# Row maxima of the attention scores: two PSUM banks in one tile, two token blocks in one VectorE operation

### What is the reference?

```python
xn  = layer_norm(layernorm(x), g_x, b_x)
q   = (xn @ w_q)                      # 16 heads of 32
k,v = split(layer_norm(ctx) @ w_kv)
attn = einsum('bhqd,bhkd->bhqk', q, k) * SCALE
attn = where(mask == 0, -1e9, attn)
attn = softmax(attn)                  # needs the maximum of each row of 128 keys
x = x + tanh(g_xattn) * ((attn @ v) @ w_proj + b_proj)
x = x + tanh(g_ffn) * ffn(layernorm(x))   # 512 -> 2048 -> 512, SiLU, dequantised weights
```

### What was edited?

The two banks become one PSUM tile of two banks. One VectorE operation reduces both banks, 2 x 512 scores for each token, to 2 x 4 maxima, and it waits for both products of the pair; the semaphore counts pairs instead of blocks. TensorE's products of blocks 2 and 3 wait for the whole first pair. The transposes and the copy use the second bank as before.

```diff
-        ps_max = [psum("ps_max0"), psum("ps_max1")]
+        ps_pair = scope.enter_context(nc.psum_tensor("ps_max", [P, 2, 512], F32))
+        ps_max = [ps_pair[:, n, :] for n in range(2)]
...
                 for t in tiles:
-                    after(pe, max_taken, TT * v + t - 1)
+                    after(pe, max_taken, TT // 2 * v + t // 2)
                     if t == 1:
                         after(pe, max_row_ready, v)
-                    nc.tensor.matmul(ps_max[t % 2][:, :], q_hi[k % 2][:, t * P:(t + 1) * P],
+                    nc.tensor.matmul(ps_max[t % 2], q_hi[k % 2][:, t * P:(t + 1) * P],
...
             def turn_maxima(i, k):
                 v = PER * i + k
-                after(pe, max_taken, TT * (v + 1))
+                after(pe, max_taken, TT // 2 * (v + 1))
...
             def take_max(i, k, tiles):
                 v = PER * i + k
                 after(dve, max_turned, v - 1)
-                for t in tiles:
-                    after(dve, max_done, TT * v + t + 1)
-                    nc.vector.reduce_max(maxima[k % 2][:, t, :], ps_max[t % 2][:, :].rearrange("p (j n) -> p j n", j=HG),
-                                         AX.X).then_inc(max_taken, 1)
+                after(dve, max_done, TT * v + tiles[1] + 1)
+                nc.vector.reduce_max(maxima[k % 2][:, tiles[0]:tiles[1] + 1, :],
+                                     ps_pair[:, :, :].rearrange("p t (j n) -> p t j n", j=HG), AX.X).then_inc(max_taken, 1)
```

More of the change, by code:

```diff
@@ L540, in turn_maxima @@
                 v = PER * i + k
-                after(pe, max_taken, TT * (v + 1))
+                after(pe, max_taken, TT // 2 * (v + 1))
                 for t in range(TT):
-                    last = nc.tensor.transpose(ps_max[1][0:HG, t * P:(t + 1) * P], maxima[k % 2][:, t, :], ident[:, :])
+                    last = nc.tensor.transpose(ps_pair[0:HG, 1, t * P:(t + 1) * P], maxima[k % 2][:, t, :], ident[:, :])
                 last.then_inc(max_turned, 1)
@@ L735, in take_maxima @@
                 after(act, max_packed[k % 2], 16 * HG * before_in_slot(i, k))
-                nc.scalar.copy(max_row[k % 2][:, :], ps_max[1][0:HG, :]).then_inc(max_row_ready, 1)
+                nc.scalar.copy(max_row[k % 2][:, :], ps_pair[0:HG, 1, :]).then_inc(max_row_ready, 1)
             def outputs_hi(i, k):
```

### Where does the old version spend its time?

How to read it: one execution, slowest core, us unless ns; L and a number is a source line. 1 busy time by engine, 2 the same in 40 slices (tenths; PEclk the granted TensorE clock), 3 DMA queues, 4 the chain that set the end, 5 groups by cost and what they waited for, 6 DMA issues and landing times.

```text
span 1150.9 us, 15594 instructions
## 1 busy us (share of the span) xinstructions
PE 1082.7 (94%) x5433; PEld 841.0 (73%) x5433; DVE 634.4 (55%) x1045; ACT 390.1 (34%) x614; POOL 337.1 (29%) x338
## 2 busy tenths in 40 slices
PE   4777999999999878999999999999999999999998
PEld 3444666667666556888888888888888888888887
DVE  5667787887887658765335335335235335335212
ACT  3467667677676623331121121121111111111110
POOL 4545576675675432202102102102102002012000
PEclk9889999999999999999999999999999999999999
DMA  7575666756756558602002001000100100200000
GB/s 260 135 204 149 184 172 200 218 158 200 201 161 189 171 179 297 196 1 73 1 1 74 1 1 39 35 1 36 36 0 18 55 0 1 73 1 1 38 1 37
DMA packets 61178, 109.20 MB, mean 95 GB/s; under 512 B 9368, under 2 KB 10560, under 8 KB 60608
## 3 DMA queue, kind: packets, MB, share of 16 engines
q1 hardware_dynamic: 58632, 104.11, 29.8%
q10 hardware_dynamic: 2488, 4.34, 1.2%
HBM read 72.51 MB, written 33.55 MB: 92 GB/s over the span
## 4 chain that ended last, share of the span: by engine, by line
PE 61%; DVE 1%; issue 0%; ACT 0%; DVEq 0%
PE ps_z L1265 10%; PE ps_z L1267 10%; PE ps_z L1266 10%; PE ps_y L219 10%; PE ps_y L220 10%; PE ps_y L221 10%; PE ps_h L1279 1%; DVE x_in L1385 0%; DVE x L1348 0%; DVE y_hi L1325 0%; DVE w_lo L177 0%; DVE w_f L171 0%; ACT w_hi L162 0%; DVE y_lo L1327 0%; DVEq L47 0%
## 5 line engine op out<-in xcount | busy, mean ns | idle before, releaser
L1325 DVE CAST y_hi<-y_f 128x512 fp32r<-128x512 f32 x128 | 63.2, 494 | 378.9 <-ACT y_f L1300 378.9
L1300 ACT ACTIVATE y_f<-ps_y,cols 128x512 f32<-128x512 f32 x128 | 88.2, 689 | 538.8 <-PE ps_y L221 538.6
L1265 PE MATMUL ps_z<-w_hi,y_hi 128*128 128x512 f32 x512 | 202.5, 395 | 3.2 <-DVE w_lo L177 3.2
L219 PE MATMUL ps_y<-xt_hi,w_hi 128*128 128x512 f32 x512 | 199.5, 390 | 1.5 <-PEq L256 1.5
L1267 PE MATMUL ps_z<-w_hi,y_lo 128*128 128x512 f32 x512 | 200.1, 391 | 0.0
L1266 PE MATMUL ps_z<-w_lo,y_hi 128*128 128x512 f32 x512 | 199.6, 390 | 0.0
L221 PE MATMUL ps_y<-xt_hi,w_lo 128*128 128x512 f32 x512 | 199.3, 389 | 0.0
L220 PE MATMUL ps_y<-xt_lo,w_hi 128*128 128x512 f32 x512 | 199.2, 389 | 0.0
L1265 PEld LDWEIGHTS ps_z<-w_hi,y_hi 128*128 128x128 f32 x512 | 96.4, 188 | 22.6 <-DVE w_lo L177 3.6
L219 PEld LDWEIGHTS ps_y<-xt_hi,w_hi 128*128 128x128 f32 x512 | 96.2, 188 | 21.9 <-issue 1.9
L1267 PEld LDWEIGHTS ps_z<-w_hi,y_lo 128*128 128x128 f32 x512 | 96.4, 188 | 20.6
(11 more groups left out here) (164 smaller groups left out, 1608.3 us busy)
## 6 DMA issues: line engine op xcount, KB each, us to landing
q_pack<-q_dram SPq DMA_DIRECT2D x96, 256.0 KB, 4.0
x_in<-in_x SPq DMA_DIRECT2D x8, 1024.0 KB, 7.3
q_dram<-q_hi SPq DMA_DIRECT2D x32, 256.0 KB, 3.0
q_dram<-q_lo SPq DMA_DIRECT2D x32, 256.0 KB, 3.1
x_dram<-x_out SPq DMA_DIRECT2D x32, 256.0 KB, 4.2
x_res<-in_x SPq DMA_DIRECT2D x30, 256.0 KB, 3.9
q_raw<-in_L_ffn_fc_q SPq DMA_DIRECT2D x6, 1024.0 KB, 18.0
s_raw<-in_L_ffn_fc_scales SPq DMA_DIRECT2D x6, 1024.0 KB, 17.2
```

What stands on the lines that cost most here:

```text
L219: nc.tensor.matmul(out, s_hi, m_hi, start=(k == 0), stop=False)
L1265: nc.tensor.matmul(ps_z[t][:, :], hi, w2_hi[:, f, :], start=(f == 0), stop=False)
L1300: nc.scalar.activation(y_f[f % 2][:, :], ps_y[f % 2][:, :], ACT.Silu, bias=b1_c[:, f:f + 1]).then_inc(y_f_ready, 1)
```

### What were the times without the change?

| what | value |
|---|---|
| median of 3 runs | 1156.13 us (1150.67 to 1157.17) |
| the profiled execution: its time, its span | 1152.72 us, 1150.9 us |
| TensorE busy | 1082.7 us (94%) |
| VectorE busy | 634.4 us (55%) |
| ScalarE busy | 390.1 us (34%) |
| GpSimd busy | 337.1 us (29%) |
| reductions to maxima on VectorE | 128 operations, 81.9 us |

### What was expected?

The prediction took TensorE's program order to set the time of the attention. A loss of 0.1 us in each of 32 units, 3 us, with the feed-forward untouched, led to 1158 us, range 1152 to 1163 us.

### Faster or slower?

Change in run time: +0.88%.

The kernel after takes 1163.40 us (median of 6 runs, 1162.44 to 1164.47), the kernel before 1154.61 us (6 runs, 1150.67 to 1157.17). The ratio is 1.0088 with a 95% interval of 1.0068 to 1.0109: it is slower by 0.9%. The profiled spans are 1160.6 and 1150.9 us.

What follows compares the result with a forecast made beforehand.

Steps and rivals of the forecast that it cites:

- the loss on the first pair: Attention, first pair's reduction: the single one ends near 312.8 us, the third product waits, about 0.1 us lost.
- the saving on VectorE: Maxima reductions: 0.07 us less for a pair, 64 pairs; the second pair's saving reaches nobody, as VectorE idles 0.99 us.
- estimated the wide reduction at 1.21 us: VectorE's one reduction of 1024 scores, estimated from single reductions of 0.68 us and two in a row of 1.27 to 1.28 us.
- an estimate of 4.5 us: VectorE time saved in all: 0.07 us less for a pair, over 64 pairs.
- about 0.1 us late in an ordinary unit: Third product, begun at 312.74 us before, waits for the single reduction ending near 312.8 us.
- 32 x 0.1 = 3 us: Attention's 32 units each lose about 0.1 us on TensorE, 3 us in all; some units will lose nothing.
- a predicted 0.1 us: Units where TensorE already waits: the next query product moves from 302.99 to only about 303.1 us.
- the chance of 0.73 for a time within 0.5%: Whole kernel: chance 0.73 for a time within 0.5%, beside 0.07 for faster and 0.20 for slower.
- case for clearly slower: Wide reduction costs 1.4 us or more, third product waits 0.3 us in every unit: about 10 us, 1165 us; slower 0.20.
- case for faster: Saved VectorE time shortens the waits behind the row statistics; the time could fall by 2 us; chance of faster 0.07.

### Why was the prediction wrong?

**The main cause.** In a unit of the attention TensorE multiplies four blocks in two pairs over two PSUM banks, and VectorE reduces each bank to its maxima; the third product reuses the first bank. Before, it waited for the first reduction alone; the one wide reduction of both banks gives them back only at its end. TensorE, whose order sets the time of the attention, loses 0.17 to 0.28 us a unit by the median unit lengths, 7.0 us if all 32 units lose so, of 8.8 us between the measured medians (1163.40 and 1154.61 us). With two separate reductions that gave both banks back together the kernel took 1162.56 us, 0.65% above before (0.44 to 0.86%). With the wide reduction for the second pair alone, whose banks TensorE needs only later in the unit, it took 1153.72 us, as before. With two reductions that both started only behind both products, but gave their banks back one by one, it took 1153.93 us, as before too.

**What held.** The prediction put the loss on the first pair, called the saving on VectorE small and off the path, and estimated the wide reduction at 1.21 us; it lasted 1.22 us. VectorE was busy 3.8 us less, for an estimate of 4.5 us. The third product was said to start about 0.1 us late in an ordinary unit; it started 0.13 us late.

**The step that failed.** "32 x 0.1 = 3 us": the loss of a unit was mis-sized. It ended the count at the third product's start and took the rest of the pair to follow as before, the fourth product 0.23 us behind the third. But the wait in front of the third product cost more than its length. Before, the weight load of the third product (312.51 us) ran beside earlier matmuls, 0.23 us ahead of the product at 312.74 us; after, load and product start together behind the wait, at 319.40 and 319.41 us. From the third product to the next query product it took 0.57 us instead of 0.45 us. So an ordinary unit lost 0.13 + 0.12 = 0.25 us. That the 0.12 us is the price of the weight load, which is no longer hidden, is read from these rows; no run tells it from another cost of a start behind a wait. The same price stands elsewhere in the kernel before: a product of the packed scores that waited for ScalarE started together with its weight load at 275.21 us, and the next product followed after 0.34 us, where 0.23 us is usual without a wait. In a unit where TensorE stood still before too, the third product came 1.27 us behind the reduction's start, as predicted, but the query product came at 1.84 us (309.56 - 307.72) for 1.66 us before (302.99 - 301.33): 0.18 us for a predicted 0.1 us. The median landed 0.4 us above the upper end of the range, and the chance of 0.73 for a time within 0.5% stood on this term.

The Trainium skill ("TensorE: Matmul & The Clock Gate", Part 2, Step-by-step) says that TensorE pulls weight loads ahead, so that the next weights load while a matmul runs. The trace agrees for the kernel before, with the load 0.23 us ahead of its product; in the kernel after, behind the wait, load and product start 0.01 us apart.

**The other ways.** The prediction's case for clearly slower was a wide reduction of 1.4 us or more and 0.3 us a unit, about 1165 us. The time came near it (1163.40 us) without its condition: the reduction took 1.22 us. Its case for faster, that the VectorE time saved would shorten the waits behind the row statistics, did not come either: with the second pair alone merged these units took 10.98 us (10.99 us before), and with the whole change 11.16 us.

**The clock was not in the sum.** In every fourth unit VectorE comes late, behind the normalisation of rows, and TensorE stands still for about 1.7 us before and 2.3 us after the change. In the trace of the change the granted clock fell to 0.50, the lower of its two levels (1.2 of 2.4 GHz), behind two of these standstills, and the two units took 1.74 and 2.00 us more than before. That the longer standstill brings these falls was the theory at first, and it did not hold: with the change taken out of exactly these units, two of them still met a fall behind standstills of 1.77 and 1.74 us; with the change in these units alone the kernel took 1154.70 us, ratio 1.0001 (0.9982 to 1.0020). The Trainium skill (the same page, Part 1) says that the clock is gated by how busy TensorE has been of late; the falls behind standstills agree with that. The falls are not the main loss, as executions of an equal mean clock show. With the two reductions released as a pair, three executions at a mean granted clock of 0.978 took 1163.8 us on average and six of the kernel before on the same chip at that clock 1156.9 us, 6.9 us apart; at 0.985 it is 1157.1 us (two) and 1151.8 us (eleven), 5.3 us apart. Whether the change makes falls more frequent stays open. From 130 to 385 us the four traces in which some first pair is released as a whole have two, two, two and one fall and the other three none (ahead of and behind that stretch all seven have some), but each kernel has one trace; the six executions of the change had mean clocks of 0.978 to 0.981, where those of the kernel before beside the experiments spread from 0.978 to 0.987.

**What stays open.** The change without the units behind the row normalisation cost 0.57% (0.38 to 0.76%), the change in these units alone 0.01% (-0.18 to 0.20%), the whole 0.88% (0.68 to 1.09%). The intervals allow the parts to add up, and they also leave room for a small rest.

### What carries over to other kernels?

Before two operations on two alternating PSUM banks are merged, look who waits for the first bank: the merged operation gives both back at its end, and the double buffer becomes a single one. A saving on an engine that idles behind the operation was worth next to nothing here (VectorE was busy 3.8 us less), while the wait put in front of a matmul cost its own length and 0.12 us more (0.13 + 0.12 us in an ordinary unit), and such a loss comes once for every unit. Where operation count is to be cut, merge where nobody waits yet: the second pair alone could be merged at no cost that could be seen (1153.72 us).

### What was not expected of the hardware?

Two reductions of 512 scores in a row took 1.27 to 1.28 us though each lasts 0.68 us, so merging them to 1.22 us saves only about 0.06 us. The Trainium skill ("VectorE: DVE Perf Modes", Rules for kernel authors) advises, for chained operations, to keep their count low; here 64 operations fewer made VectorE's work 3.8 us shorter and the kernel 8.8 us longer.

A standstill of TensorE of about 1.7 us can pass without a trace or cost 1.6 us (14.19 against 12.60 us for a unit of the same kind): in the kernel before the clock stayed at 1.00 behind 1.68 us in one unit, and with the change everywhere but in the first pairs of these units it fell to 0.50 behind 1.77 us in a unit of the same kind.
